# A two-layer attention and MoE kernel on one core: the prologue's stacking transfers, projections and W1 split rearranged

### Which function is being tuned?

```python
# layer 0: modulated linear y, then attention over 4 blocks of 128 tokens;
# block e uses the first m = 128 / 2**e features of its normalised tokens
y = clip(einsum(x * style, W) * demod + bias, -256, 256)
for e in range(4):
    xn = layernorm(y[:, block e]); xm = xn[..., :m]
    q, k, v = xm @ q_w[:, :m].T + q_b, ...k..., ...v...
attn = softmax(q @ k.T * D ** -0.5)          # 8 heads of 16 features, 512 keys
x = x + (attn @ v) @ o_w[:m, :m].T + o_b + y # blockwise, padded to 128
# layer 1: q = k = v = modulated linear of x, 16 heads of 8 features;
# the softmax runs over the heads within each token
z = modulated(softmax(scores) @ kx)
g = softmax(z @ Wg + bg); the best 2 of 8 experts, weights normalised
x = x + sum_e g_e * (gelu(z @ W1[e] + b1[e]) @ W2[e] + b2[e])   # hidden size 512
```

### Which lines change?

Each stacking transfer now writes the q part and the k part of one pair to every sixth partition (g, g+6, ... below 96), six transfers for a batch instead of twelve; q and k stacks lie in one tile. Both batches are projected before the first scores, with one 512-column matmul for each of q and k over zero-padded xn instead of one for each block. W1 and x2 are split by a float32r copy on ScalarE and a subtraction on VectorE, instead of four operations on GpSimd (W1, x2 of units 1 and 2) or VectorE (x2 of the others). The squares of the early weights move from GpSimd to ScalarE, the ones of the key stack are written earlier, W2's load is issued ahead of the row-maximum transfers, and VectorE's order of work in the prologue is changed.

```diff
-        qst = sb("qst", [P, H0, T], BF16)
-        kst = sb("kst", [P, H0, T], BF16)
+        qkst = sb("qkst", [P, H0, 2, T], BF16)
+        qst, kst = qkst[:, :, 0, :], qkst[:, :, 1, :]
...
-            def stack(b, which, high):
-
-                dst, order, ready, loaded = ((qst, Q_PARTS, "qhi_ok" if high else "qparts_ok", f"qst_ld{b}"),
-                                             (kst, K_PARTS, "khi_ok" if high else "kparts_ok", f"kst_ld{b}"))[which]
-                sp.wait_ge(s[ready], b + 1)
-                for g, part in enumerate(order):
-                    if (part == 0) == high:
-                        sp.dma_start(dst[g * DH0:(g + 1) * DH0, :, :], parts[:, b, which, part, :]).then_inc(s[loaded], 16)
+            def stack(b, g):
+
+                q_part, k_part = Q_PARTS[g], K_PARTS[g]
+                first = parts[:, b, 0, q_part, :]
+                both = bass.AP(tensor=first.tensor, offset=first.offset, ap=[list(first.ap[0]), [(3 + k_part - q_part) * T, 2], [1, T]])
+                sp.dma_start(qkst[g:STACK:PARTS, :, :, :].rearrange("p h i t -> p (h i) t"), both).then_inc(s[f"st_ld{b}"], 16)
+
+            def stack_all(b):
+
+                sp.wait_ge(s["qhi_ok"], b + 1)
+                sp.wait_ge(s["khi_ok"], b + 1)
+                stack(b, 0)
+                sp.wait_ge(s["qmid_ok"], b + 1)
+                stack(b, 2)
+                sp.wait_ge(s["qparts_ok"], b + 1)
+                stack(b, 5)
+                sp.wait_ge(s["kmid_ok"], b + 1)
+                stack(b, 1)
+                stack(b, 3)
+                sp.wait_ge(s["kparts_ok"], b + 1)
+                stack(b, 4)
...
-            for high in (True, False):
-                stack(0, 0, high)
-                stack(0, 1, high)
+            stack_all(0)
+            sp.dma_start(w2[:, :, :, :], a["w2"]).then_inc(s["ld_moe"], 16)
             for n in range(3):
                 minus_max(n)
-            sp.dma_start(w2[:, :, :, :], a["w2"]).then_inc(s["ld_moe"], 16)
             sp.wait_ge(s["sT_ps"], HALVES * H0 * 2)
-            for high in (True, False):
-                stack(1, 0, high)
-                stack(1, 1, high)
+            stack_all(1)
...
-            pool.wait_ge(s["ld_early"], 16)
-            w = early_in[:, 0:3 * D].rearrange("p (j d) -> p j d", j=3)
-            pool.tensor_tensor(sqw, w, w, ALU.mult).then_inc(s["sqw_ok"], 1)
-
-            pool.memset(vaug[:, :, :, :], 0.0).then_inc(s["vaug_zero"], 1)
-            pool.wait_ge(s["vaug_zero"], 1)
+            pool.memset(xn, 0.0).then_inc(s["xn_zero"], 1)
+
+            pool.wait_ge(s["const_ok"], 3)
+            pool.wait_ge(s["xn_zero"], 1)
+            pool.memset(kst[STACK:STACK + 3, :, :], 1.0).then_inc(s["kones"], 1)
+            pool.wait_ge(s["kones"], 1)
+            pool.memset(vaug[:, :, :, DH0 + 1:PAD], 0.0)
             pool.memset(vaug[:, :, :, DH0:DH0 + 1], 1.0).then_inc(s["vaug_ok"], 1)
 
             for b in range(B):
                 pool.wait_ge(s[f"ld_x{b}"], 16)
                 pool.wait_ge(s["y_ok"], b + 1)
                 pool.tensor_tensor(xy[:, cols(b)], xT[:, cols(b)], y[:, cols(b)], ALU.add).then_inc(s["xy_ok"], 1)
-            pool.wait_ge(s["xy_ok"], B)
-            pool.memset(kst[STACK:STACK + 3, :, :], 1.0).then_inc(s["kones"], 1)
-
-            pool.wait_ge(s["ld_w1"], 16)
-            pool.wait_ge(s["kones"], 1)
-            for c in range(0, E, 2):
-                part = w1[:, c:c + 2, :].rearrange("p e f -> p (e f)")
-                high, low = (t[:, c:c + 2, :].rearrange("p e f -> p (e f)") for t in (w1h, w1l))
-                scaled, rest = (w_scratch[:, i * 2 * F:(i + 1) * 2 * F] for i in range(2))
-                pool.tensor_scalar(scaled, part, SPLIT, None, ALU.mult).then_inc(s["w1_scaled"], 1)
-                pool.wait_ge(s["w1_scaled"], c // 2 + 1)
-                pool.tensor_tensor(rest, scaled, part, ALU.subtract).then_inc(s["w1_rest"], 1)
-                pool.wait_ge(s["w1_rest"], c // 2 + 1)
-                pool.tensor_tensor(high, scaled, rest, ALU.subtract).then_inc(s["w1_high"], 1)
-                pool.wait_ge(s["w1_high"], c // 2 + 1)
-                pool.tensor_tensor(low, part, high.bitcast(F32), ALU.subtract).then_inc(s["w1_ok"], 1)
-                pool.wait_ge(s["w1_ok"], c // 2 + 1)
...
-            def split_x2(c):
-
-                n = c - 1
-                pool.wait_ge(s["x2_ok"], c + 1)
-                pool.wait_ge(s["h_ps"], c * E * 2)
-                pool.tensor_scalar(x2s, x2T, SPLIT, None, ALU.mult).then_inc(s["x2_scaled"], 1)
-                pool.wait_ge(s["x2_scaled"], n + 1)
-                pool.tensor_tensor(x2u, x2s, x2T, ALU.subtract).then_inc(s["x2_rest"], 1)
-                pool.wait_ge(s["x2_rest"], n + 1)
-                pool.tensor_tensor(x2h[:, :], x2s, x2u, ALU.subtract).then_inc(s["x2_high"], 1)
-                pool.wait_ge(s["x2_high"], n + 1)
-                pool.tensor_tensor(x2l[:, :], x2T, x2h[:, :].bitcast(F32), ALU.subtract).then_inc(s["x2_split"], 1)
-                pool.wait_ge(s["x2_split"], c + 1)
...
-            for c in range(U):
-                u = c - 1
-                if u >= 0 and adds_on_pool(u):
-                    add_scaled(u, RING)
-                if splits_on_pool(c):
-                    split_x2(c)
-                if u >= 0 and adds_on_pool(u):
-                    add_scaled(u, RING + 1)
-                    add_scaled(u, RING + 2)
-                if c + 1 < U:
-                    second_key_products(c + 1)
-                if u >= 0 and adds_on_pool(u):
-                    add_scaled(u, RING + 3)
+            second_key_products(1)
+            for u in range(U):
+                if adds_on_pool(u):
+                    for e in range(RING, E - 1):
+                        add_scaled(u, e)
+                    second_key_products(u + 2)
+                    add_scaled(u, E - 1)
...
-            def project(b, w, bank, blocks=range(NT)):
-
-                for e in blocks:
-                    m = D >> e
-                    here, x_e, w_e = PB[:, bank, e * P:(e + 1) * P], xn[0:m, cols(b, e)], late_in[0:m, LATE[w]]
-                    last = mm(here, x_e, w_e, start=True, stop=True) if w == "v" else mm(here, w_e, x_e, start=True, stop=True)
-                    if e == NT - 1:
-                        last.then_inc(s[f"{w}_ps"], 1)
+            def project(b, w, bank):
+
+                if w == "v":
+                    for e in range(NT):
+                        last = mm(PB[:, bank, e * P:(e + 1) * P], xn[:, cols(b, e)], late_in[:, LATE[w]], start=True, stop=True)
+                else:
+                    last = mm(PB[:, bank, :], late_in[:, LATE[w]], xn[:, cols(b)], start=True, stop=True)
+                last.then_inc(s[f"{w}_ps"], 1)
 
             spread_std(0)
+            spread_std(1)
+            for b in range(B):
+                last = mm(PB[:, 2, P * b:P * (b + 1)], style2[:, 1, b:b + 1].to_broadcast([P, P]), sqw[:, 1, :], start=True, stop=True)
+            last.then_inc(s["demk_ps"], 1)
             pe.wait_ge(s["xn_ok"], 1)
             pe.wait_ge(s["std_ok"], B)
             project(0, "q", 0)
             project(0, "k", 1)
+            pe.wait_ge(s["xn_ok"], B)
+            project(1, "q", 5)
+            project(1, "k", 7)
             pe.wait_ge(s["sdemk_ok"], 1)
             project(0, "v", 2)
-            spread_std(1)
+            project(1, "v", 6)
...
             for h in range(GROUP + 1):
                 max_scores(0, h)
-                project(1, "qk"[h // NT], (5, 7)[h // NT], (h % NT,))
             pe.wait_ge(s["sdem_ok"], 1)
             pe.wait_ge(s["identb_ok"], 1)
             max_rows(0)
             for h in range(GROUP + 1, H0):
                 max_scores(0, h)
-                project(1, "k", 7, (h % NT,))
...
+            go(sqw, early_in[:, 0:3 * D].rearrange("p (j d) -> p j d", j=3), ACT.Square).then_inc(s["sqw_ok"], 1)
...
-                go(xn[:, cols(b)], xw[:, cols(b)], ACT.Identity, bias=vec[:, V_NB:V_NB + 1]).then_inc(s["xn_ok"], 1)
+                for e in range(NT):
+                    m = D >> e
+                    last = go(xn[0:m, cols(b, e)], xw[0:m, cols(b, e)], ACT.Identity, bias=vec[0:m, V_NB:V_NB + 1])
+                last.then_inc(s["xn_ok"], 1)
...
+                if u:
+                    act.wait_ge(s["h_ps"], u * E * 2)
+                act.wait_ge(s["x2_ok"], u + 1)
+                go(x2h[:, :], x2T, ACT.Copy).then_inc(s["x2_high"], 1)
...
+            def w1_high(c):
+
+                go(w1h[:, c * EC:(c + 1) * EC, :].rearrange("p e f -> p (e f)"), w1[:, c * EC:(c + 1) * EC, :].rearrange("p e f -> p (e f)"), ACT.Copy).then_inc(s["w1_high"], 1)
+
+            act.wait_ge(s["xn_zero"], 1)
             scale_shift(0)
+            scale_shift(1)
             heads(0, 0, 0)
             heads(0, 1, 1)
-            scale_shift(1)
             heads(1, 0, 5)
+            heads(1, 1, 7)
+            act.wait_ge(s["ld_w1"], 16)
```

(87 more changed lines are left out.)

### Where does the old version spend its time?

One profiled execution on the slowest core, in us unless ns is written; L12 is line 12 of the kernel. 1 busy time (PEld: TensorE's weight loads), 2 busy tenths in 40 slices (PEclk: granted clock), 3 DMA queues, 4 the chain that ended last, 5 costly groups with the idle time before them and its releaser, 6 DMA issues.

```text
span 285.0 us, 4275 instructions
## 1 busy us (share of the span) xinstructions
PE 233.0 (82%) x1657; PEld 180.2 (63%) x1657; DVE 186.3 (65%) x341; ACT 133.5 (47%) x283; POOL 73.7 (26%) x49
## 2 busy tenths in 40 slices
PE   3948222869988787799889997988999979999995
PEld 3446121424454146586765995776599869998995
DVE  3553998888966772677979259796925888570212
ACT  1312001026723722335686664578666785557440
POOL 4499999920003100003000074000006600000000
PEclk9975555555995579669999999999999999999999
DMA  6801970000007089000000000000000000000000
GB/s 174 351 0 27 121 73 0 2 2 1 0 2 291 6 105 116 2 0 2 2 1 2 2 0 18 2 3 0 2 2 1 3 18 0 2 0 22 0 2 18
DMA packets 5746, 9.83 MB, mean 35 GB/s; under 512 B 790, under 2 KB 4958, under 8 KB 5470
## 3 DMA queue, kind: packets, MB, share of 16 engines
q1 hardware_dynamic: 5726, 9.56, 16.3%
HBM read 5.84 MB, written 0.52 MB: 22 GB/s over the span
## 4 chain that ended last, share of the span: by engine, by line
PE 55%; DVE 22%; ACT 9%; issue 4%; DMA 4%; POOL 3%; SPq 2%; DVEq 0%; ACTq 0%; POOLq 0%
PE PB L588 15%; PE PB L453 6%; PE PB L568 5%; DVE nmax L990 4%; PE PB L570 4%; PE PB L569 4%; PE PB L481 4%; PE PB L471 4%; DMA qst<-parts 3%; DVE pT L960 3%; PE PB L434 3%; ACT pT L783 3%; POOL early L216 3%; ACT hT L847 2%; SPq L278 2%
## 5 line engine op out<-in xcount | busy, mean ns | idle before, releaser
L847 ACT ACTIVATE hT<-PB,early_in 128x256 f32<-128x256 f32 x128 | 51.0, 473 | 32.7 <-PE PB L570 32.3
L588 PE MATMUL PB<-w,hT 128*128 128x128 f32 x512 | 63.0, 276 | 0.0
L588 PEld LDWEIGHTS PB<-w,hT 128*128 128x128 f32 x512 | 60.2, 192 | 0.4
L990 DVE TENSOR_REDUCE nmax<-PB 128x1 f32<-128x512 f32 x64 | 40.6, 684 | 9.7 <-PE PB L453 9.4
L568 PE MATMUL PB<-x2h,w1h 128*128 128x256 f32 x128 | 42.1, 329 | 2.7 <-ACT hT L847 2.4
L783 ACT ACTIVATE pT<-PB 128x512 f32<-128x512 f32 x64 | 35.1, 595 | 12.3 <-PE PB L471 12.0
L453 PE MATMUL PB<-kst,qst 96*128 96x512 bf16 x64 | 26.9, 482 | 13.5 <-ACT early L760 7.1
L569 PE MATMUL PB<-x2l,w1h 128*128 128x256 f32 x128 | 36.8, 288 | 0.0
L570 PE MATMUL PB<-x2h,w1l 128*128 128x256 f32 x128 | 36.8, 287 | 0.0
L1127 DVE SCALAR_TENSOR_TENSOR xT<-PB,comb,xT 128x128 f32<-128x128 f32 x48 | 14.6, 346 | 28.8 <-PE PB L588 28.5
L471 PE MATMUL PB<-qst,kst 99*128 99x256 bf16 x128 | 26.7, 326 | 7.7 <-ACT pT L783 7.5
(11 more groups left out here) (143 smaller groups left out, 342.5 us busy)
## 6 DMA issues: line engine op xcount, KB each, us to landing
hT<-in_w SPq DMA_DIRECT2D x1, 2048.0 KB, 10.5
w<-in_w SPq DMA_DIRECT2D x1, 2048.0 KB
qst<-parts SPq DMA_DIRECT2D x12, 128.0 KB, 5.0
kst<-parts SPq DMA_DIRECT2D x12, 128.0 KB, 5.9
late_in<-in_late SPq DMA_DIRECT2D x1, 718.0 KB, 6.5
xT<-in_xT SPq DMA_DIRECT2D x2, 256.0 KB, 4.1
out<-xT SPq DMA_DIRECT2D x4, 128.0 KB, 1.8
early_in<-in_early SPq DMA_DIRECT2D x1, 278.5 KB, 3.1
```

Of the source, the lines that this page charges most:

```text
L588: last = mm(PB[:, OUTB[e], t * P:(t + 1) * P], hT[:, k % RING, f, t * P:(t + 1) * P], w2[:, e, f, :], start=(f == 0), stop=(f == FT - 1))
L847: go(hT[:, k % RING, f, :], PB[:, HIDB + f // 2, (f % 2) * UT:(f % 2 + 1) * UT], ACT.Gelu_apprx_tanh, bias=early_in[:, EARLY["b1"]][:, e * ...
L990: v_.tensor_reduce(nmax[:, u, i, h:h + 1], PB[:, MAXB + n % 2, :], AX.X, ALU.max, negate=True).then_inc(s["smax_red"], 1)
```

### What were the times without the change?

| | before |
|---|---|
| median of 3 runs | 287.38 us |
| the profiled execution's own time | 286.79 us |
| its span | 285.0 us |
| PE (TensorE) busy | 233.0 us, 82% |
| DVE (VectorE) busy | 186.3 us, 65% |
| ACT (ScalarE) busy | 133.5 us, 47% |
| POOL (GpSimd) busy | 73.7 us, 26% |

### What was expected?

Up to the first score matmuls the kernel was taken as bound by VectorE, slowed by GpSimd's W1 split. Sum: 287.4 - 14 - 6 - 4 = 263.4 us; predicted 263.5 us, range 256.5 to 271.5.

### Did it help?

New time over old: 0.9164, so faster.

| | before | after |
|---|---|---|
| median | 287.52 us (4 runs, 287.08 to 287.82) | 263.83 us (4 runs, 262.81 to 264.71) |
| ratio to before | | 0.9164, 95% interval 0.9128 to 0.9200 |
| the profiled execution's own time | 286.79 us | 264.71 us |
| its span | 285.0 us | 262.9 us |
| PE / DVE / ACT / POOL busy | 233.0 / 186.3 / 133.5 / 73.7 us | 223.6 / 168.8 / 141.9 / 27.1 us |

The account below looks back on a forecast made before the run.

Parts of the forecast that it names:

- VectorE slowed by GpSimd: Prologue: taking the W1 split off GpSimd frees VectorE; first scores start at 34 us instead of 48.09, 14 us earlier.
- fall in the time of the split: Prologue: the slow ones of the eight diagonal scalings, up to 2430 ns, run during GpSimd's W1 split.
- The first stage of scores, from the first score matmul to the first residual, gains 6 us: Batch 1's projections and ScalarE's k copy no longer delay the exponentials; 6 us net after added W1 subtractions.
- mostly in waiting time: First stage of scores: the added W1 subtractions cost VectorE about 4.5 us, mostly while it would be waiting.
- The second stacking gains 4 us: Wait before the experts: transfer-bound; spread partitions and half the issues make it faster, at most 5 us, 4 taken.
- Transfers faster because of the spread: Second stacking: the same bytes to partitions spread over 96 instead of 16 in a row move faster; 4 us taken.
- Nothing from 116 us on: Experts to the end: TensorE is busy 155.60 of 169 us, so moving x2's split changes 0 to 1 us either way.
- The feared losses: Ways to a slower kernel: slower spread transfers, W2's load ahead of row-maximum transfers, clock longer at half level; slower 0.03.
- the worst of them, 292 us: Both batches' stackings: every-sixth-partition transfers take twice as long, about 13 us more each, VectorE stays slow; about 292 us.

### Why the total of 263.4 us was nearly met (263.8 measured), and which terms of the sum were not

The main cause is two waits of the prologue that had to go together: VectorE was slowed by GpSimd, above all by its W1 split, and the stacking transfers were slowed by writing 16 partitions in a row. With the W1 split put back on GpSimd the changed kernel was 14 us slower; with the transfers put back in a row, 12 us slower. The two add to more than the whole gain of 23.7 us, as each wait in part hides behind the other until both are gone: with the split alone moved, the old kernel's first scores came at 41.4 us instead of 48.1, held by transfers, and with the transfers spread as well at 35.8. From the other side, moving the W1 split alone took 11 us off the old kernel, spreading the transfers as well made it 17.7 us, and the rest of the change added 4.8 us. The spread alone was not tried in the old kernel.

**VectorE slowed by GpSimd: right, but the split was not alone.** The forecast put the first scores at 34 us instead of 48.09 and they came at 34.2. With the split back on GpSimd they came at 48.5 again. The stretched operations have their large operands in SBUF (bfloat16 copy up to 1.79 us instead of 0.43, subtraction 2.71 instead of 0.69); one with a PSUM input took 0.74 us either way. Not every operation within SBUF was stretched: a reciprocal took 1.75 us either way. And the long diagonal scalings did not all "fall in the time of the split", as the prediction read its rows: two of batch 0's took 2354 and 2220 ns beside a GpSimd memset (14.14 to 17.64 us) ahead of it, and did so again (2362 and 2228 ns) with the split moved and the transfers spread. The change moves this memset to 2.0 us. The Trainium skill, "SBUF — State Buffer", section "Who interferes with whom", says that VectorE and GpSimd share one pair of SBUF ports, held for a whole instruction, and that VectorE needs it in its two-port modes and, against a GpSimd operation that reads SBUF, for a second SBUF input. The trace agrees in the main: a stretched subtraction began 0.2 us behind a GpSimd operation of 2.40 us and ended 0.6 us after it, as if it had waited for it. It does not agree everywhere: three scalings of 280 to 285 ns ran within a GpSimd operation of 2.77 us. The ports themselves no trace shows.

**The first stage of scores, from the first score matmul to the first residual, gains 6 us: wrong, it gained 2.1 (39.1 us before, 37.0 after).** Its first half did what was forecast: with batch 1's projections and ScalarE's k copy out of the way, the exponentials began 12.1 us after the first scores instead of 17.8. The step that failed is that the added W1 subtractions would fall "mostly in waiting time". Only the first did. Two ran directly ahead of the denominators' reciprocal and one ahead of the normalisation, at a place where the next matmuls hang on VectorE. With these three moved behind the second denominators, the changed kernel gained 3.3 us in the trace (first residual at 67.9 instead of 71.2 us) and about 2 us in the time. From the exponentials to the first residual it took 21.6 us, as before (21.3), against 24.9 in the changed kernel.

**The second stacking gains 4 us: nearly, 2.5 to 3.** The transfers became much faster, but the first unit's x2 comes out of the mixing chain at 97.8 us and ends the wait in their place. In the old kernel x2 was split by 114.3 us and the first expert matmul came 2.8 us later, at 117.1; in the new one it was split by 97.8 and the matmul came at 98.1.

**Transfers faster because of the spread: right, and its worth stood in two terms.** With 16 partitions in a row the first stacking took 16.8 us instead of 9.4 and the second made the experts wait 4.7 us for it. I had put all of the prologue's 14 us down to VectorE's work and named the transfers only in the second stacking, as a term of 4 us. With VectorE fast and the transfers in a row, the first scores started at 40.2 us: 6 of the 14 us are the spread's. Half as many issues were not tried by themselves; the old twelve transfers, spread, landed 2.4 to 2.5 us after issue instead of 5.0 to 6.5 and let the scores start at 35.8 us, so the rest of the change (merging them, the projections, the memset's place, the order of work) brought 1.6 us at that mark. The Trainium skill, "SBUF — State Buffer", section "Door 1: The DMA port swizzle", puts bandwidth down to the ports that the partitions reach, four for partitions 0 to 15, with 104 GB/s measured. This case agrees where each transfer wrote 16 partitions in a row: 106 GB/s over the second stacking (90 to 105 us). With every sixth partition it was 194 GB/s (84 to 92 us).

**Nothing from 116 us on: wrong, 3.1 us.** From the first expert matmul to the end the old kernel took 167.9 us and the new one 164.8. The expert matmuls L568 to L570 were busy 115.7 us before and 112.2 us after for the same work. Two parts add up to the 3.1 us. TensorE's clock in their first 14 us was granted at 0.56 and then 0.67 before and at 1.00 after. With the transfers in a row, the changed kernel had 0.50 and then 0.73 there, and its experts took 166.6 us, 1.8 more than with the spread; so about 1.8 us are the clock's, which the forecast had at nothing. It is no rule that a lower clock costs time here: with the three subtractions moved, the clock was 0.90 and 0.87 and the experts took the same 164.8 us.

The other 1.3 us come later, at a clock of 1.00. Counted from the first GELU, the GELUs of the second, third and fourth unit begin at 53.4, 103.1 and 135.4 us in the old kernel and at 51.6, 100.6 and 132.4 in the new one, so the lag grows from 1.8 to 2.5 and 3.0 us. In the new kernel with transfers in a row (53.3, 102.3, 134.0) it stays at 1.6 to 1.7. The growth stands in all three kernels that keep the old x2 split and the old order of GpSimd's work (1.2 us or more), and is at most 0.3 us in those with the new; which of the two it is was not tried. For x2's split, "0 to 1 us" was thus nearly right.

Before, from 116 us (start and end, length, busy us of PE, PEld, DVE, ACT, POOL, granted clock, DMA share, GB/s):

```profile
116.00:120.00 4.00, 3.73 (x16) 2.76 (x14) 3.09 (x8) 2.43 (x5) 0.00 (x0) 0.56 0.00 0
120.00:130.00 10.00, 9.55 (x46) 7.77 (x46) 7.79 (x27) 3.60 (x9) 2.11 (x1) 0.67 0.00 0
```

After, from the first expert matmul:

```profile
98.10:102.10 4.00, 3.59 (x21) 2.42 (x21) 3.83 (x12) 2.51 (x6) 0.00 (x0) 1.00 0.00 0
102.10:112.10 10.00, 8.62 (x53) 6.36 (x52) 8.07 (x24) 4.78 (x12) 2.58 (x1) 1.00 0.00 0
```

The old kernel came out of the wait for the second stacking with a clock near half (0.56 over the first 4 us), and so did the new one with transfers in a row (0.50). But with the W1 split on GpSimd, where there was no such wait, the clock was down to 0.78 as well; what makes it fall there stays open.

So the total was close because misses cancelled: 14 + 2 + 3 + 3 us in the traces against 14 + 6 + 4 + 0 forecast. The traces differ by 22.1 us and the medians by 23.7; the profiled run of after was its slowest.

The feared losses did not come. Transfers to every sixth partition are faster, the clock did not stay low for longer (its mean rose from 0.86 to 0.91), and W2's load ahead of the row-maximum transfers held nothing up that the marks show; its order was not tried by itself. The price of the worst of them, 292 us, does not follow from its own terms: 263.4 + 2 x 13 is 289.4 us, and 303.4 with VectorE's 14 us lost as well.

### What carries over to other kernels?

When an engine's identical operations differ five- or ninefold in length (here 268 to 2430 ns), ask what runs beside the long ones, and price the change by the short ones. Two waits that end at the same point must be priced together: taking one away gives only the distance to the other. Work added to an engine "in its idle time" has to be placed against the wait that ends there; a busy share does not tell where that is.

### What did the runs show of the hardware that was not expected?

- The same 1.5 MB within SBUF took 16.5 and 16.8 us when each transfer wrote 16 partitions in a row, and 9.4 us (first stacking, up to the first score matmul) when it wrote every sixth one. The DMA engines' busy share was 0.9 or more either way and does not tell the two apart; the GB/s do (106 against 194 in the second stacking).
- On VectorE a reciprocal of 128x256 took 1.74 to 1.75 us with GpSimd busy or idle, while a bfloat16 copy of 128x512 grew up to fourfold (0.43 to 1.79 us).
- A float32r copy of 128x1024 took 1.04 us on ScalarE and the subtraction 1.1 to 1.2 us on VectorE; the four GpSimd operations that did the same took 10.2 us together (11.4 + 10.1 + 9.6 + 9.6 us for four pieces).
